# First attention: value products in halves between the score products, turned blocks through the score ring

## Chip, cores and metric

The kernel runs on one core of a Trainium2 chip. The metric is the device time of one execution in microseconds (us); of several executions the median counts. TensorE computes matrix products into PSUM (eight banks of 512 f32 columns, 128 partitions), ScalarE applies activations, VectorE reduces and combines, GpSimd does small element-wise work, and SP's queue starts most DMAs.

## What is computed

Two layers, each a gated pair of an attention and a feed-forward part. The change lies in the attention of the first layer, which is this much of the reference:

```python
# x: (4, 1024, 128), 16 heads of 8 features
q, k = _apply_rope(q, cos, sin), _apply_rope(k, cos, sin)
scores = jnp.einsum('bhsd,bhtd->bhst', q, k) * SCALE
attn = jax.nn.softmax(scores, axis=-1)
out = jnp.einsum('bhst,bhtd->bhsd', attn, v)
```

Everything else (layer norms, projections, local attention with GELU part, the second attention and the routed experts) is the same in both kernels.

## The kernel before

`split_attention` handles 16 units, each one batch row with four heads. For each unit and head there are 1024 queries and 1024 keys. Queries go in two halves of 512. A unit has 64 **steps**: half, then block of 128 keys, then head, so four steps (the four heads on one key block) make a **group**, and a unit has 16 groups.

Each step has one **score product** (`shifted_scores`, L698): keys of 128 rows against 512 queries, with the row maximum already subtracted through three extra contraction rows. It writes one of three PSUM banks used in turn (`stbank`). ScalarE takes the exponential from there into `probs` (L769), a ring of eight buffers. Once the four exponentials of a group are there, the **value products** (`values`, L708) multiply them with the values: four f32 products of 512 columns, one for each head, side by side in 32-column tiles of the array, summed over the eight key blocks of a half in PSUM bank 7. In the order of TensorE they stand after the last step of the next group. After a half, ScalarE copies bank 7 to `accs` (L762).

The row maxima must be known one half ahead. So beside the score products run **maximum products** (`max_scores`, L672): for each of the 32 pairs of head and query tile of a unit, two products of 512 keys into two neighbouring banks (`wide`, two slots of two banks in turn), one in an even step and one in the following odd step. VectorE reduces the 1024 columns of a slot to one maximum for each query (L799). They run `AHEAD` = 24 pairs ahead of the steps, so from step 16 on they belong to the next unit. Score product and maximum product of a step lie in different halves of the array's rows, and TensorE runs them at the same time (a **pair** below).

Four times a unit a slot of `wide` is used for something else. Twice the maxima, split into three bf16 parts by six small GpSimd instructions (`negate`, L607 to L617), are **turned** by a transpose (L681), copied by VectorE (L805) and sent by six DMAs of SP's queue into the extra rows of the queries (`rows`, L638). Twice the finished `accs` are turned by four f32 transposes (**outputs**, L688), and VectorE forms reciprocal (L810) and product (L812) from PSUM. These jobs stand in one numbered list with the maxima (`plan`): a slot is taken when VectorE has finished the job two before (`slot_free`), and VectorE works the list off in order.

```python
    def slot_free(eng, base, n):
        if not isinstance(base, int) or base + n >= 2:
            eng.wait_ge(s_jobdone, base + (n - 1))
```

A score product waits until the exponential of three steps before is done (`st_free`). Every engine works its instructions off in the order written. Units 1 to 14 run in a loop over two units.

Of the kernel before, what the change touches and what calls it, by code (L numbers as in the profile page):

```python
# [13 lines left out]
P = 128  # L14
# [459 lines left out]
def split_attention(nc, sem, arena, bank, identb, identf, qk_rows, v_rows, out_rows):  # L474
# [11 lines left out]
    RING = 2 * heads  # L486
# [3 lines left out]
    FIRST = AHEAD + 1  # L490
    JOBS = WIDE + 4
    extra = {heads + 3: ("out", 1), LAG + heads: ("turn", 1), HALF + heads + 3: ("out", 0), LAG + HALF + heads: ("turn", 0)}

    def plan(first, last):

        jobs = []
        for step in range(STEPS):
            if step % 2 == 0:
                if step < LAG:
                    jobs.append((step, "max", AHEAD + step // 2))  # L500
                elif not last:
                    jobs.append((step, "next", (step - LAG) // 2))
            elif step in extra or step - 1 in extra:
                which = extra[step] if step in extra else extra[step - 1]
                if not (first and which == ("out", 1)) and not (last and which == ("turn", 0)):
                    jobs.append((step, *which))
        return [(step, n + first, kind, which) for n, (step, kind, which) in enumerate(jobs)]

    def id_of(kind, which, last=False):
        return next(n for _, n, k, w in plan(False, last) if (k, w) == (kind, which))  # L510
# [17 lines left out]
    accs = arena.f32(N)  # L528
    rden = arena.f32(2, CT * heads)
# [13 lines left out]
    s_acc = sem(name + "_acc")  # L543
    s_chain = sem(name + "_chain")
    NL = 4 * len(RUNS) + 1
    ROWS = 2 * MR

    def wide(n):

        return bank.run(2 * (n % 2), 2)  # L550

    def stbank(n):

        return bank[4 + n % 3]

    acc = bank[7]
    CHAIN = 2

    def st_free(eng, base, n, before):

        if n >= 3:
            eng.wait_ge(s_exp, base + (n - 2))
        elif before:
            eng.wait_ge(s_exp, base + (1 - before + max(j for j in range(before) if j % 3 == n % 3)))

    def slot_free(eng, base, n):

        if not isinstance(base, int) or base + n >= 2:
            eng.wait_ge(s_jobdone, base + (n - 1))

    def job_base(u):

        return u * JOBS + (FIRST - 1)
# [5 lines left out]
    with nc.Block() as block:  # L579
# [17 lines left out]
        def _(pool):  # L597
# [21 lines left out]
            negate(0, 0, HT)  # L619
            negate(1, 1, job_base(0) + next(n for _, n, k, w in plan(True, False) if (k, w) == ("max", WIDE - 1)) + 1)  # L620
            with pool.Fori(0, UNITS - 1) as v:
                negate(2 * v + 2, 0, job_base(v) + id_of("next", HT - 1) + 1)
                negate(2 * v + 3, 1, job_base(v + 1) + id_of("max", WIDE - 1) + 1)

        @block.sync
        def _(sp):
# [4 lines left out]
            def rows(s, half, done):  # L631

                sp.wait_ge(s_jobdone, done)
# [7 lines left out]
            def unit(u, s, following):  # L641

                if following:
                    sp.wait_ge(s_exp, u * STEPS)
                    load(sp, u + 1, 1 - s, 0)
                    load(sp, u + 1, 1 - s, 1)
                    sp.wait_ge(s_pv, u * GROUPS)
                    load_values(u + 1, 1 - s)
                rows(s, 1, job_base(u) + id_of("turn", 1, not following) + 1)
                if following:  # L650
                    rows(1 - s, 0, job_base(u) + id_of("turn", 0) + 1)
# [3 lines left out]
            rows(0, 0, HT + 2 + 1)  # L655
            sp.wait_ge(s_cleared_later, 1)
            unit(0, 0, True)
            with sp.Fori(0, UNITS // 2 - 1) as i:
                unit(2 * i + 1, 1, True)
                unit(2 * i + 2, 0, True)  # L660
            unit(UNITS - 1, 1, False)
# [3 lines left out]
        def _(pe):  # L665
            def max_scores(s, k, n, keys, wait):
# [3 lines left out]
                if keys == 0:  # L670
                    wait()
                ins = nc.tensor.matmul(wide(n)[:, CW * keys:CW * (keys + 1)],  # L672
# [5 lines left out]
            def max_transpose(u, half, n, wait):  # L678
                pe.wait_ge(s_parts, 2 * u + half + 1)
                wait()  # L680
                nc.tensor.transpose(wide(n)[:, 0:P // 2].bitcast(BF16), maxall, identb).then_inc(s_job, 1)  # L681

            def outputs(u, half, n, wait):

                pe.wait_ge(s_acc, 2 * u + half + 1)
                wait()
                for t in range(CT):
                    last = nc.tensor.transpose(wide(n)[:, P * t:P * (t + 1)],  # L688
                                               accs[:, CW * half + P * t:CW * half + P * (t + 1)], identf)
                last.then_inc(s_job, 1)  # L690

            def shifted_scores(u, s, step, first):
# [3 lines left out]
                st_free(pe, STEPS * u, step, 0 if first else STEPS)  # L696
                rows = slice(RT * r, RT * r + KP + MR)
                nc.tensor.matmul(stbank(step), K[s][rows, c // CT, hp, P * (c % CT):P * (c % CT + 1)], Q[s][rows, half, hp, :],  # L698
                                 start=True, stop=True).then_inc(s_st, 1)

            def values(u, s, g, first):

                half, c = divmod(g, TB)
                pe.wait_ge(s_exp, STEPS * u + heads * (g + 1))
                if c == 0 and not (first and half == 0):
                    pe.wait_ge(s_acc, 2 * u + half)
# [6 lines left out]
            def unit(u, s, first=False, last=False):  # L713
                base = job_base(u)
                jobs = plan(first, last)
                for step in range(STEPS):
                    if step % HALF == 0:
                        pe.wait_ge(s_rows[s][step // HALF], arrived(ROWS, u, s))
# [1880 lines left out]
```

## Time and profile before

| what | value |
|---|---|
| median of 3 runs | 2796.5 us (2794.53 to 2796.93) |
| profiled execution, its own time | 2792.84 us |
| its span, first to last instruction | 2791.1 us |
| TensorE, VectorE, ScalarE, GpSimd busy | 81%, 61%, 53%, 25% of the span |
| mean granted TensorE clock | 0.918 |
| first attention, steps of the 16 units | about 179 to 895 us |

The profile's busy shares are means over stages with different limits. The rows that carry the argument are therefore taken from the stage that the change touches, as windows, groups of instructions by line, and the timeline. A group's "idle before" is the time that its engine sat idle just ahead of its instructions, with what ended the wait behind the arrow. Durations of neighbouring instructions of one engine can overlap a little, so starts are compared rather than durations added.

### The profile page before, as it was taken

Reading aid. Unit: us, or ns where it says so; the run is one execution under the profiler, and the core shown is the slowest. Engines: PE = TensorE matmul, PEld = TensorE weight load, DVE = VectorE, ACT = ScalarE, POOL = GpSimd, SP = SyncE. Lnnn points to the kernel's source line nnn. Section 1 sums busy time; section 2 is a strip of 40 time slices with the busy share of each in tenths; the row PEclk is TensorE's granted clock in tenths of the full one; section 3 lists DMA queues with packets and bytes.
Section 4 is the critical chain, followed back from the end, with each engine's and each line's share of the span. In section 5 each row is a group of like instructions: output and inputs, shape, how many; then the busy total and the mean of one; then the engine's idle time right before and its main releaser. Section 6 shows DMA issues by size and latency. Waiting matters only on the chain. (4 is left out here: it accounts for less than half of the span.)

```text
span 2791.1 us, 54047 instructions
## 1 busy us (share of the span) xinstructions
PE 2268.4 (81%) x16148; PEld 1011.4 (36%) x16148; DVE 1712.2 (61%) x2729; ACT 1469.8 (53%) x2900; POOL 703.0 (25%) x782
## 2 busy tenths in 40 slices
PE   4379888888886899968699969562479999999995
PEld 2112222222221477745367745341243333333333
DVE  5489888888883677735677736463035555555542
ACT  1237777777776577632477643451224444444452
POOL 2100000000000777821677731101300000000025
PEclk8669999999999899989899989785679999999997
DMA  4511010101101122212222212585331221211113
GB/s 134 158 39 39 20 39 20 39 26 33 32 27 43 39 54 52 53 48 72 71 54 52 53 47 69 139 215 151 98 98 46 61 60 32 59 60 52 39 40 83
DMA packets 228983, 177.50 MB, mean 64 GB/s; under 512 B 59195, under 2 KB 201461, under 8 KB 228597
## 3 DMA queue, kind: packets, MB, share of 16 engines
q1 hardware_dynamic: 219736, 165.87, 21.6%
q10 hardware_dynamic: 7068, 5.95, 0.8%
q0 software_dynamic: 2048, 4.20, 0.6%
q8 instruction: 51, 0.84, 0.1%
q14 instruction: 80, 0.65, 0.1%
HBM read 99.31 MB, written 58.73 MB: 57 GB/s over the span
## 5 line engine op out<-in xcount | busy, mean ns | idle before, releaser
L799 DVE TENSOR_REDUCE arena<-banks 128x1 f32<-128x1024 f32 x512 | 606.8, 1221 | 87.1 <-PE banks L672 74.5
L769 ACT ACTIVATE arena<-banks 128x512 f32<-128x512 f32 x1024 | 535.7, 603 | 197.7 <-PE banks L698 197.4
L408 DVE TENSOR_REDUCE arena<-banks 128x1 f32<-128x512 f32 x512 | 343.4, 691 | 266.4 <-PE banks L289 266.3
L385 ACT ACTIVATE arena<-banks 128x512 f32<-128x512 f32 x512 | 301.3, 598 | 347.7 <-PE banks L312 344.9
L672 PE MATMUL banks<-arena 48*128 48x512 bf16 x1024 | 341.3, 399 | 63.0 <-DMA arena<-qk 36.1
L698 PE MATMUL banks<-arena 51*128 51x512 bf16 x1024 | 317.7, 387 | 57.6 <-ACT arena L769 55.5
L312 PE MATMUL banks<-arena 96*128 96x512 bf16 (+1 forms) x1024 | 307.5, 384 | 1.9 <-DMA arena<-arena 1.9
L708 PE MATMUL banks<-arena 128*32 128x512 f32 x2048 | 276.2, 612 | 0.1
L323 PE MATMUL banks<-arena 128*64 128x512 f32 x1024 | 275.9, 617 | 0.0
L289 PE MATMUL banks<-arena 96*128 96x512 bf16 x512 | 199.9, 392 | 24.6 <-DMA arena<-qk 15.4
L698 PEld LDWEIGHTS banks<-arena 51*128 51x128 bf16 x1024 | 77.6, 94 | 375.4 <-ACT arena L769 343.9
L1291 POOL TENSOR_TENSOR arena<-arena 128x16 f32<-128x16 f32 x64 | 186.3, 2911 | 69.1 <-DVE arena L1495 68.1
L607 POOL TENSOR_TENSOR arena<-arena 128x16 f32<-128x16 f32 x32 | 7.0, 218 | 665.8 <-DVE arena L799 665.8
L312 PEld LDWEIGHTS banks<-arena 96*128 96x128 bf16 (+1 forms) x1024 | 77.7, 97 | 265.1 <-ACT arena L385 168.0
L1285 POOL TENSOR_TENSOR arena<-arena 128x1024 f32<-128x1024 f32 x64 | 151.2, 2362 | 57.9 <-issue 46.4
L231 POOL TENSOR_TENSOR arena<-arena 128x8 f32<-128x8 f32 x32 | 6.4, 201 | 591.4 <-DVE arena L416 591.4
L1321 PE MATMUL banks<-arena 128*128 128x512 f32 x256 | 129.9, 632 | 14.9 <-DVE arena L1515 10.0
L1460 ACT ACTIVATE arena<-banks,arena 128x128 f32<-128x128 f32 x512 | 139.7, 402 | 0.4 <-DVE arena L1521 0.4
L1295 POOL TENSOR_TENSOR arena<-arena 128x1024 f32<-128x1024 f32 x64 | 121.8, 1903 | 19.1 <-PE banks L1338 17.5
L672 PEld LDWEIGHTS banks<-arena 48*128 48x128 bf16 x1024 | 76.1, 94 | 138.4 <-DVE arena L799 93.7
L1474 ACT ACTIVATE arena<-banks 128x512 f32<-128x512 f32 x64 | 38.3, 598 | 143.6 <-PE banks L1393 143.6
L1384 PEld LDWEIGHTS banks<-arena 128*64 128x64 f32 x2048 | 70.4, 137 | 96.3 <-issue 91.6
(223 smaller groups left out, 3339.0 us busy)
## 6 DMA issues: line engine op xcount, KB each, us to landing
arena<-qk SPq DMA_DIRECT2D x186, 128.0 KB
arena<-arena SPq DMA_DIRECT2D x128, 132.0 KB, 2.3
v<-arena SPq DMA_DIRECT2D x64, 256.0 KB, 3.5
arena<-v SPq DMA_DIRECT2D x32, 512.0 KB
qk<-arena SPq DMA_DIRECT2D x64, 192.0 KB, 2.9
stream<-arena SPq DMA_DIRECT2D x24, 256.0 KB, 2.3
arena<-qk SPq DMA_DIRECT2D x62, 96.0 KB
arena<-arena SPq DMA_DIRECT2D x288, 2.0 KB
```

The source lines that it names most:

```text
L289: nc.tensor.matmul(sbank(n), Q[s][0:KP, 0, half, h, P * t:P * (t + 1)], K[s][0:KP, 0, h, CW * keys:CW * (keys + 1)], start=True, stop=True ...
L312: last = nc.tensor.matmul(stbank(step), K[s][0:rows, st, h, P * c:P * (c + 1)], Q[s][0:rows, st, half, h, :], start=(st == 0), stop=(st == ...
L323: last = nc.tensor.matmul(acc[half][M * h:M * (h + 1), :], V[s][:, c, M * h:M * (h + 1)], probs[:, (heads * g + h) % RING, :], start=(c == ...
L385: nc.scalar.activation(probs[:, n % RING, :], stbank(n), ACT.Exp, scale=scale).then_inc(s_exp, 1)
L408: nc.vector.tensor_reduce(halfmax[:, pair, k % 2:k % 2 + 1], sbank(n), AX.X, ALU.max)\
L672: ins = nc.tensor.matmul(wide(n)[:, CW * keys:CW * (keys + 1)], Q[s][RT * r:RT * r + KP, half, hp, P * t:P * (t + 1)], K[s][RT * r:RT * r ...
L698: nc.tensor.matmul(stbank(step), K[s][rows, c // CT, hp, P * (c % CT):P * (c % CT + 1)], Q[s][rows, half, hp, :], start=True, stop=True).t ...
L708: last = nc.tensor.matmul(acc[M * h:M * (h + 1), :], V[s][:, c, M * h:M * (h + 1)], probs[:, (heads * g + h) % RING, :], start=(c == 0), s ...
L769: nc.scalar.activation(probs[:, n % RING, :], stbank(n), ACT.Exp, scale=scale)\
L799: nc.vector.tensor_reduce(rowmax[half][:, at:at + 1], wide(n), AX.X, ALU.max).then_inc(s_jobdone, 1)
L1285: nc.gpsimd.tensor_tensor(rot, t1, t2, ALU.add).then_inc(s["rot"], 1)
L1291: nc.gpsimd.tensor_tensor(rnorm, clipped, power, ALU.pow).then_inc(s["rn"], 1)
```

## The change

The value products of a group are issued in two parts of 256 columns each: part 0 in the step 4g+6, part 1 in the step 4g+8, both between the score products and each right behind the first product of that step. The ring `probs` grows from 8 to 16 buffers. The turned maxima and the turned outputs leave the slots of `wide`: they become entries in the order of the score banks (`entries`, `stbank`), at steps 8, 20, 40 and 52, are copied out of PSUM by ScalarE, and VectorE forms the outputs from a copy in SBUF (`turned`). The slots of `wide` hold maxima only. Waits and semaphore counts follow. The core of the diff:

```diff
-    RING = 2 * heads
+    RING = 4 * heads
...
-    extra = {heads + 3: ("out", 1), LAG + heads: ("turn", 1), HALF + heads + 3: ("out", 0), LAG + HALF + heads: ("turn", 0)}
+    beside = {2 * heads: ("out", 1), LAG + heads: ("turn", 1), HALF + 2 * heads: ("out", 0), HALF + LAG + heads: ("turn", 0)}
+    TURNS = STEPS + len(beside)
+
+    def entries(first, last):
+
+        list_ = [("turn", 0)] if first else []
         for step in range(STEPS):
...
+            list_.append(("step", step))
+            if step in beside and not (first and beside[step] == ("out", 1)) and not (last and beside[step] == ("turn", 0)):
+                list_.append(beside[step])
+        return list_
...
-    def slot_free(eng, base, n):
-
-        if not isinstance(base, int) or base + n >= 2:
-            eng.wait_ge(s_jobdone, base + (n - 1))
...
+    def ring_free(eng, u, e, first):
+
+        if e >= 3:
+            eng.wait_ge(s_exp, TURNS * u + (e - 2))
...
             def rows(s, half, done):
 
-                sp.wait_ge(s_jobdone, done)
+                sp.wait_ge(s_exp, done)
...
-                nc.tensor.transpose(wide(n)[:, 0:P // 2].bitcast(BF16), maxall, identb).then_inc(s_job, 1)
+                nc.tensor.transpose(stbank(e)[:, 0:P // 2].bitcast(BF16), maxall, identb).then_inc(s_st, 1)
...
-                for h in range(heads):
-                    last = nc.tensor.matmul(acc[M * h:M * (h + 1), :], V[s][:, c, M * h:M * (h + 1)],
-                                            probs[:, (heads * g + h) % RING, :],
-                                            start=(c == 0), stop=(c == TB - 1), tile_position=(0, M * h))
-                last.then_inc(s_pv, 1)
+                cols = slice(CW // 2 * part, CW // 2 * (part + 1))
+                for h in range(heads):
+                    ins = nc.tensor.matmul(acc[M * h:M * (h + 1), cols], V[s][:, c, M * h:M * (h + 1)],
+                                           probs[:, (heads * g + h) % RING, cols],
+                                           start=(c == 0 and part == 0), stop=(c == TB - 1 and part == 1), tile_position=(0, M * h))
+                ins.then_inc(s_pv, 1)
...
+                    shifted_scores(s, which, e)
...
+                    k = AHEAD + which // 2
+                    if k < WIDE:
+                        max_scores(u, s, k, which % 2)
+                    elif not last:
+                        max_scores(u + 1, 1 - s, k - WIDE, which % 2)
+                    g, at = divmod(which - 6, heads)
+                    if at % 2 == 0:
+                        part = at // 2
+                        if g >= 0:
+                            values(u, s, g, part, first, last)
...
+                    nc.scalar.activation(maxrows[which], stbank(e)[:, 0:P // 2].bitcast(BF16), ACT.Copy).then_inc(s_exp, 1)
...
+                    nc.scalar.activation(turned[:, CW * which:CW * (which + 1)], stbank(e), ACT.Copy).then_inc(s_exp, 1)
...
-                nc.vector.tensor_copy(maxrows[half], wide(n)[:, 0:P // 2].bitcast(BF16)).then_inc(s_jobdone, 1)
```

On TensorE, in the first unit, a group without a turned block reads before (L698 score product, L672 maximum product, L708 value products, which appear as 4 tiles of 32x512):

```order
L698 MATMUL banks<-arena 128x512
L672 MATMUL banks<-arena 128x512
L698 MATMUL banks<-arena 128x512
L672 MATMUL banks<-arena 128x512
L698 MATMUL banks<-arena 128x512
L672 MATMUL banks<-arena 128x512
L698 MATMUL banks<-arena 128x512
L672 MATMUL banks<-arena 128x512
L708 MATMUL banks<-arena 32x512 x4
```

The same place on TensorE of the changed kernel, where L690 is the score product, L667 the maximum product and L702 a part of the value products:

```order
L690 MATMUL banks<-arena 128x512
L667 MATMUL banks<-arena 128x512
L702 MATMUL banks<-arena 32x256 x4
L690 MATMUL banks<-arena 128x512
L667 MATMUL banks<-arena 128x512
L690 MATMUL banks<-arena 128x512
L667 MATMUL banks<-arena 128x512
L702 MATMUL banks<-arena 32x256 x4
L690 MATMUL banks<-arena 128x512
L667 MATMUL banks<-arena 128x512
```

The value products, one block of four before, are two blocks now, and each stands between the two maximum products that fill one slot.

At a turned output TensorE reads before, in the first unit (L688 the four transposes):

```order
L672 MATMUL banks<-arena 128x512
L698 MATMUL banks<-arena 128x512
L672 MATMUL banks<-arena 128x512
L688 MATMUL banks<-arena 128x128 x4
L708 MATMUL banks<-arena 32x512 x4
L698 MATMUL banks<-arena 128x512
L672 MATMUL banks<-arena 128x512
```

The transposes stand behind the second maximum product of a slot and ahead of the value products. A turned output on TensorE of the changed kernel (L681 the four transposes; first unit, step 40 and what follows it):

```order
L690 MATMUL banks<-arena 128x512
L667 MATMUL banks<-arena 128x512
L702 MATMUL banks<-arena 32x256 x4
L681 MATMUL banks<-arena 128x128 x4
L690 MATMUL banks<-arena 128x512
L667 MATMUL banks<-arena 128x512
```

The transposes now stand between the two maximum products of a slot, behind a half of the value products; the turned maxima at steps 20 and 52 (L675) stand likewise.

## Rows read from the trace of the kernel before

**Rows 1.** Windows, stage of the first attention: us, busy by engine, clock, DMA

```profile
250.00:860.00 610.00, 526.43 (x3627) 134.54 (x3623) 532.21 (x519) 465.37 (x898) 35.06 (x162) 0.99 0.10 29
860.00:895.00 35.00, 26.84 (x169) 6.50 (x169) 2.80 (x7) 26.89 (x53) 1.30 (x6) 1.00 0.01 1
```

**Rows 2.** Groups of instructions by line, 250 to 850: busy, mean ns, idle before

```profile
L799 DVE TENSOR_REDUCE arena<-banks 128x1 f32<-128x1024 f32 x429 | 508.9, 1221 | 72.0 <-PE banks L672 60.2
L769 ACT ACTIVATE arena<-banks 128x512 f32<-128x512 f32 x856 | 447.9, 603 | 142.2 <-PE banks L698 142.2
```

**Rows 3.** Timeline, one group of four score products, starts and durations

```profile
409.10 1.07 PE L708 MATMUL banks<-arena 128*32 128x512 f32 x8
410.10 0.39 PE L698 MATMUL banks<-arena 51*128 51x512 bf16 x1
410.60 2.06 ACT L769 ACTIVATE arena<-banks 128x512 f32<-128x512 f32 x4 [0.41 <-PE banks L698]
411.25 0.39 PE L698 MATMUL banks<-arena 51*128 51x512 bf16 x1 [0.15 <-ACT arena L769]
411.57 1.06 PE L708 MATMUL banks<-arena 128*32 128x512 f32 x8
```

**Rows 4.** Timeline of TensorE, last unit, VectorE without work

```profile
870.07 1.06 PE L708 MATMUL banks<-arena 128*32 128x512 f32 x8
872.54 1.06 PE L708 MATMUL banks<-arena 128*32 128x512 f32 x8
```

**Rows 5.** Timeline of VectorE, before the score products begin

```profile
159.36 12.96 DVE L799 TENSOR_REDUCE arena<-banks 128x1 f32<-128x1024 f32 x11
```

**Rows 6.** Timeline of VectorE in the loop over two units

```profile
360.70 0.25 DVE L810 RECIPROCAL arena<-banks 128x16 f32<-128x16 f32 x1
361.11 0.29 DVE L812 TENSOR_TENSOR arena<-banks,arena 128x128 f32 x1 [0.16 <-DVE arena L810]
370.52 0.21 DVE L805 COPY arena<-banks 128x128 bf16<-128x128 bf16 x1
371.31 1.23 DVE L799 TENSOR_REDUCE arena<-banks 128x1 f32<-128x1024 f32 x1 [0.57 <-PE banks L672]
449.83 0.25 DVE L810 RECIPROCAL arena<-banks 128x16 f32<-128x16 f32 x1
```

**Rows 7.** Timeline of ScalarE where the loop over two units turns

```profile
444.91 2.06 ACT L769 ACTIVATE arena<-banks 128x512 f32<-128x512 f32 x4 [1.69 <-PE banks L698]
```

**Rows 8.** Timeline, maximum products on TensorE and the reductions of VectorE

```profile
421.51 0.59 PE L672 MATMUL banks<-arena 48*128 48x512 bf16 x2
421.95 4.83 DVE L799 TENSOR_REDUCE arena<-banks 128x1 f32<-128x1024 f32 x4 [0.31 <-PE banks L672]
424.36 0.39 PE L672 MATMUL banks<-arena 48*128 48x512 bf16 x1
```

**Rows 9.** Lines by source: durations ns min/median/max, 256 and 512 columns

```profile
L1913 PE MATMUL banks<-arena x64: 379/379/797, 1779.6 to 1900.9; 128*128 128x256 f32 x64
L708 PE MATMUL banks<-arena x1720: 592/617/1059, 249.5 to 849.1; 128*32 128x512 f32 x192
```

**Rows 10.** Timeline of TensorE at a turned output and at turned maxima

```profile
425.70 0.66 PE L688 MATMUL banks<-arena 128*128 128x128 f32 x4 [0.41 <-DVE arena L799]
426.29 1.06 PE L708 MATMUL banks<-arena 128*32 128x512 f32 x8
413.31 0.23 PE L681 MATMUL banks<-arena 128*128 128x128 bf16 x1
413.47 0.39 PE L698 MATMUL banks<-arena 51*128 51x512 bf16 x1
```

**Rows 11.** Timeline of GpSimd and of SP's queue at turned maxima

```profile
410.73 0.22 POOL L607 TENSOR_TENSOR arena<-arena 128x16 f32<-128x16 f32 x1 [20.32 <-DVE arena L799]
412.21 0.22 POOL L617 TENSOR_TENSOR arena<-arena 128x16 bf16<-128x16 f32 x1
414.63 4.07 SPq L638 DMA_DIRECT2D arena<-arena  x6
```

More of the change, by code:

```diff
@@ L528, in split_attention @@
     accs = arena.f32(N)
+    turned = arena.f32(N)
     rden = arena.f32(2, CT * heads)
@@ new lines, in collect, with unit @@
+            def collect(u, half):
+                act.wait_ge(s_pv, 2 * (GROUPS * u + TB * (half + 1)))
+                nc.scalar.activation(accs[:, CW * half:CW * (half + 1)], acc, ACT.Copy).then_inc(s_acc, 1)
+            def unit(u, s, first=False, last=False):
+                for e, (kind, which) in enumerate(entries(first, last)):
+                    entry(u, s, e, kind, which, first)
+                    if (kind, which) == ("step", heads) and not first:
+                        collect(u - 1, 1)
+                    if (kind, which) == ("step", HALF + heads):
+                        collect(u, 0)
@@ L776, in _ @@
             act.wait_ge(s_cleared, 2)
             load(act, 0, 0, 1)
-            unit(0, first=True)
-            unit(1, second=True)
+            unit(0, 0, first=True)
             with act.Fori(0, UNITS // 2 - 1) as i:
-                unit(2 * i + 2)
-                unit(2 * i + 3)
-            outputs(UNITS - 1, 1, True)
+                unit(2 * i + 1, 1)
+                unit(2 * i + 2, 0)
+            unit(UNITS - 1, 1, last=True)
+            collect(UNITS - 1, 1)
+            entry(UNITS - 1, 1, len(entries(False, True)), "out", 1, False)
@@ L813, in outputs @@
                     dst.rearrange("p a t (h d) -> p (a t) h d", d=hd), out[:, :, :, 0:hd],
-                    rd.unsqueeze(3).broadcast_to([P, CT, heads, hd]), ALU.mult).then_inc(s_jobdone, 1)
-            def unit(u, s, first=False, last=False):
-                base = job_base(u)
-                for _, n, kind, which in plan(first, last):
-                    dve.wait_ge(s_job, base + n + 1)
-                    if kind in ("max", "next"):
-                        maxima(u if kind == "max" else u + 1, which, n)
-                    elif kind == "turn":
-                        of = u + 1 - which
-                        rows(of, s if which else 1 - s, which, n, not (first and which))
-                    else:
-                        outputs(u - which, which, n)
@@ L828, in _, with unit @@
-            n = 0
-            for k in range(AHEAD):
-                dve.wait_ge(s_job, n + 1)
-                maxima(0, k, n)
-                n += 1
-                if k == HT + 1:
-                    dve.wait_ge(s_job, n + 1)
-                    rows(0, 0, 0, n, False)
-                    n += 1
-            unit(0, 0, first=True)
+                    rd.unsqueeze(3).broadcast_to([P, CT, heads, hd]), ALU.mult).then_inc(s_norm, 1)
+            def unit(u, first=False, last=False):
+                for step in range(0, STEPS, 2):
+                    k = AHEAD + step // 2
+                    if k < WIDE:
+                        maxima(u, k)
+                    elif not last:
+                        maxima(u + 1, k - WIDE)
+                    if step == 3 * heads and not first:
+                        outputs(u - 1, 1, TURNS * u + number("out", 1) + 1)
+                    if step == HALF + 3 * heads:
+                        outputs(u, 0, TURNS * u + number("out", 0, first, last) + 1)
@@ L846, in _ @@
-            dve.wait_ge(s_job, job_base(UNITS - 1) + n + 1)
-            outputs(UNITS - 1, 1, n)
+            unit(UNITS - 1, last=True)
+            outputs(UNITS - 1, 1, TURNS * (UNITS - 1) + len(entries(False, True)) + 1)
     arena.at = mark
```

209 lines of the change are left out of this document (94 added, 115 removed).

## The prediction

> **What bounds the kernel now.** First come the windows of the first attention's stage [rows 1]. With 532.21 of 610.00 us VectorE is the busiest engine, and TensorE's granted clock is 0.99, so the higher level (2.4 GHz) almost throughout. The second row is the last unit, where no reductions are left. The groups by line [rows 2] say where VectorE's work is: 429 reductions of 1221 ns, with 72.0 us of idle time before them. In 600 us that is one reduction each 1.40 us. How fast could they follow each other? Where nothing else ran, eleven took 12.96 us [rows 5]: (12.96 - 1.22) / 10 = 1.174 us from start to start, 2.35 for the two of a group.
>
> The timeline of one group [rows 3] shows what it really takes. Value products start at 409.10, the next pair at 410.10 (1.00 later). ScalarE starts 0.50 after that (410.60), and its first exponential lets the fourth score product start at 411.25, 0.65 later. The next value products follow at 411.57, after 0.32. The sum is 2.47 us, a closed loop: with three score banks, the fourth score product waits for the first exponential, and the exponential waits behind the whole block of value products. That this loop, not VectorE, sets the pace is seen in the last unit, where VectorE has nothing to do: 870.07 to 872.54 is 2.47 us again [rows 4].
>
> On top come the four turned blocks of a unit. From the reciprocal at 360.70 to that at 449.83 [rows 6] the loop over two units takes 89.13 us. Its 32 groups account for 32 x 2.47 = 79.04, and 10.09 is left. Where the loop turns, ScalarE idles 1.69 us instead of 0.41 [rows 3, 7], so 1.28 is the loop's own. The other 8.81 are four outputs and four turned maxima, 2.20 for one of each. One sees one of them on VectorE: 0.57 us idle after the copy of turned maxima [rows 6], because the turned block keeps the next maxima from being made early.
>
> **The change, part by part.** There are 15 x 16 + 4 = 244 groups with maximum products, and 12 in the last unit without; 30 of the 32 pairs of turned blocks lie among the former.
>
> *Value products in two blocks.* A block costs, from its start to the next pair, 1.00 us now [rows 3]. Of that, 2 x 2 x 512 columns at 2.4 GHz would be 0.853, if each of a product's two records makes two passes; this is an estimate, but a record of 256 columns is 592 - 379 = 213 ns shorter than one of 512 [rows 9], which is just 2 x 256 / 2.4. So a half block is 1.00 - 2 x 0.213 = 0.57 us to the next pair. The other change of array shape costs 0.32 - 0.21 = 0.11 ahead of the block, as a pair alone streams 512 / 2.4 = 0.213. TensorE's sum for a group is then 2 x (0.32 + 0.57) + 2 x 0.215 = 2.21 us, where it was 0.32 + 1.00 + 3 x 0.215 = 1.97: longer, but under the pace.
>
> The old loop is broken by this. An exponential starts 0.50 after its score product and frees the bank 0.65 later; the exponentials follow each other at 2.06 / 4 = 0.52 [rows 3], so three banks leave 3 x 0.52 - 1.15 = 0.4 us of play, about what a half block takes out. ScalarE alone would then need 2.06 a group, and TensorE with 2.21 is the limit in the last unit. That gives 12 x (2.47 - 2.21) = 3 us.
>
> Where maximum products run, another loop takes over. A slot's first product waits for the reduction that frees it, and it starts when that ends: 424.36 is the end of the reduction that began at about 421.95 + 1.20, after 1.22 [rows 8]. Behind it now stands a half block, so the slot's second product comes 0.32 + 0.57 = 0.89 later instead of 0.22. The reduction starts 0.44 after the second product (421.51 to 421.95) and takes 1.22. The loop is 0.89 + 0.44 + 1.22 + 0.01 = **2.56 us a group**, for either slot, against VectorE's 2.35 and the 2.47 of now. A group gets 0.09 longer: 244 x 0.09 = **+22 us**.
>
> What does the second half block cost by a rule? By the rows, entry and exit of a block cost 0.11 + 0.15, and there are two blocks a group instead of one. The Trainium skill, TensorEngine Tiling (Array Packing), section Key Properties, says that changing the tiling mode, not just the tile, drains TensorE; it speaks against this change, and the trace agrees with its 0.26 us a block. If a half block came without a drain, the slot's loop would be 0.64 + 0.44 + 1.23 = 2.31, VectorE's 2.35 would be the pace, and this term would be 244 x (2.35 - 2.47) = -29 us instead of +22.
>
> *Turned blocks through the score ring.* Before, one of each cost 2.20. Now the output's four transposes stand in a slot's loop and delay it by 0.59 (425.70 to 426.29) [rows 10]. Reciprocal and product stay on VectorE, about 0.66 from 360.70 to where the next reduction could follow (361.11 + 0.25) [rows 6], less its play of 2.56 - 2.35 = 0.21 in that group, 0.45. Their source is SBUF instead of PSUM; the rows have no such case, and I take them as equal (at most 0.25 less or more). The turned maxima delay by 0.16 (413.31 to 413.47), taken as 0.20 for a further change of shape [rows 10]; VectorE's copy of 0.21 is gone. The sum is 1.24, against 2.20: 30 x -0.96 = **-29 us**. The ends: 0.8 if VectorE's part and the transposes overlap (-42), 1.7 if the ring stalls TensorE besides (-15).
>
> ScalarE gets four more copies a unit, of at most 0.6 each (an exponential of 512 columns is 603 ns [rows 2]), 2.4 in 16 x 2.56 = 41 us, beside 64 x 0.52 = 33. That lies within its idle time, 142.2 us in 600 [rows 2], so nothing. If the cover were gone it would be 2.4 x 15 = 36 us.
>
> *Waits and queues.* The turned maxima must be split by GpSimd before TensorE reaches step 20. The last reduction of a half starts 0.44 after its product in step 15, ends 1.22 later, and the six GpSimd instructions go from 410.73 to 412.43 [rows 11], so 0.44 + 1.22 + 1.70 = 3.4 us in all. Five steps plus a half block are about 3.8. It fits by 0.4; if not, the lateness is that of one slot, once a half. SP's queue waits for ScalarE's copy and then issues six DMAs in 4.07 us [rows 11]. The rows are needed at step 32, some 6.8 us after the turn (3 x 2.56 - 0.9); the copy is done about 0.8 after it, so 6.8 - 0.8 - 4.07 = 1.9 us are left for the last DMA to land. Before, the issues ended at 418.70 [rows 11] and step 32 began one pair ahead of 421.51 [rows 8], so 2.6 us were left. I take nothing, with up to 0.4 a half as the bad end (+12 us).
>
> *The end.* After the last value products ScalarE's copy stands between transposes and VectorE: +0.6, and one more half block, so +1 us.
>
> **Sum:** +22 - 29 - 3 + 1 = **-9 us**. Against the profiled execution's own 2792.84 us this is 2783.8. That execution is 3.7 us under the median of 2796.5 shown; against the median it is **2787.5 us**, and I predict that.
>
> **The rivals.** 0.2% (5.6 us) is about what a measurement of this kernel can tell from no change. The sum is a small difference of two large terms, so the group's length decides: each 0.01 us is 2.4 us in all, and the change breaks even at 2.60.
>
> *A, the slot's loop is shorter than the sum of its parts.* VectorE then sets the pace, at 2.35 to 2.47: 22 to 51 us less than my sum, so 2736 to 2766, 2751 as the middle. For it speaks that weights may be loaded ahead while a pair streams; against it that the entry of 0.32 and the exit of 1.00 were the same in each group I read [rows 3].
>
> *B, slower: the half block is longer than half the streaming.* Its place is between the two maximum products of a slot, and its price is the fixed part of 0.26, if each block's exit grows because eight short products with their own weights must be issued. At 0.71 instead of 0.57 the group is 2.70, and the time 244 x 0.14 = 34 us over mine: 2821. It decides from a half block of 0.61 on. Against it: the 0.57 follows from measured rows, if the difference of widths holds in a tiled array too.
>
> *C, the ring of three banks stalls at the turned blocks.* TensorE waits for a score bank behind a copy, or at step 32 for the maxima's rows. By 0.5 us a half this is 30 x 0.5 = +15: 2802.
>
> *D, the change does not break the old loop.* The last unit's groups would stay at 2.47 and the others at 2.56 or more. I count it in B.
>
> **Chances:** my forecast (group 2.52 to 2.60, time 2778 to 2797) 0.40; A 0.25; B with D 0.25; C 0.10. Faster by over 0.2% (below 2790.9): all of A and 0.27 of my own case, 0.52. Within 0.2% (to 2802.1): the other 0.13 of my own, 0.04 of B, 0.01 of C, 0.18. Slower: the rest of B and C, 0.30. The range reaches into A down to a group of 2.41 (2787.5 - 0.15 x 244 = 2751) and into B up to 2.67 (2814), which leaves out about 0.1 on each side.
>
> **What would show it.** In the changed profile a half block followed by a pair 0.57 later, first and second maximum product of a slot 0.89 apart, a group of 2.56 us with VectorE idle about 0.2 in each, and 2.2 in the last unit. The loop over two units should be 32 x 2.56 + 4 x 1.24 + 1.28 = 88.2 us against 89.13. A reduction each 1.18 without idle time would show A, a half block over 0.61 B, TensorE's waits on ScalarE or on DMA at steps 8, 20 and 32 C. I would be wrong in mechanism if VectorE's reductions had no idle time ended by the maximum products.

## The result and the profile after

| what | before | after |
|---|---|---|
| median of 20 runs each, us | 2796.89 (2793.87 to 2809.41) | 2807.25 (2801.1 to 2814.67) |
| ratio | | 1.003 (95%: 1.002 to 1.004) |
| profiled execution, its span | 2792.84, 2791.1 | 2810.31, 2808.5 |
| mean granted TensorE clock | 0.918 | 0.915 |

The change makes the kernel slower, by 10.4 us between the medians. The profiled execution of after is 3.1 us over its median and that of before 4.1 under its own, so the two traces stand 17.4 us apart; that is the difference which the rows have to explain.

The windows of the stage in the kernel after come first (columns as in [rows 1]):

```profile
250.00:860.00 610.00, 584.97 (x5187) 169.43 (x5186) 519.80 (x474) 484.12 (x923) 33.77 (x156) 0.97 0.10 30
398.00:423.00 25.00, 22.25 (x189) 5.81 (x183) 17.72 (x17) 16.98 (x34) 0.83 (x4) 0.86 0.18 57
372.00:397.00 25.00, 24.69 (x224) 7.14 (x221) 22.32 (x23) 20.57 (x40) 1.30 (x6) 1.00 0.01 2
```

In the same 610 us VectorE now gets through 474 instructions instead of 519, partly because four copies a loop are gone, partly because the stage is slower. The second and third rows show that the loss isn't even: of two stretches of 25 us one runs at a clock of 1.00, and the other, in which TensorE's loop over two units turns, at 0.86.

The groups by line of the kernel after, 250 to 850, answer to [rows 2]:

```profile
L814 DVE TENSOR_REDUCE arena<-banks 128x1 f32<-128x1024 f32 x414 | 501.8, 1223 | 84.9 <-PE banks L667 64.8
L763 ACT ACTIVATE arena<-banks 128x512 f32<-128x512 f32 x828 | 447.2, 597 | 109.8 <-PE banks L690 107.4
L690 PE MATMUL banks<-arena 51*128 51x512 bf16 x828 | 261.7, 393 | 17.3 <-issue 17.3
```

414 reductions instead of 429. The last row was the surprise: TensorE stands 17.3 us at score products and waits for nothing that the profile shows ("issue").

The timeline of the kernel after, a steady stretch and then the turn of the loop (weight loads left out):

```profile
401.28 0.39 PE L667 MATMUL banks<-arena 48*128 48x512 bf16 x1
401.59 0.64 PE L702 MATMUL banks<-arena 128*32 128x256 f32 x8
...
402.17 0.39 PE L690 MATMUL banks<-arena 51*128 51x512 bf16 x1
402.17 0.39 PE L667 MATMUL banks<-arena 48*128 48x512 bf16 x1
...
403.90 0.39 PE L667 MATMUL banks<-arena 48*128 48x512 bf16 x1
...
406.13 0.39 PE L690 MATMUL banks<-arena 51*128 51x512 bf16 x1
...
409.24 0.38 PE L690 MATMUL banks<-arena 51*128 51x512 bf16 x1 [2.72 <-issue]
...
410.24 0.60 PE L690 MATMUL banks<-arena 51*128 51x512 bf16 x1
...
410.92 1.22 DVE L814 TENSOR_REDUCE arena<-banks 128x1 f32<-128x1024 f32 x1 [3.11 <-PE banks L667]
411.21 1.08 PE L702 MATMUL banks<-arena 128*32 128x256 f32 x8
...
412.90 1.23 DVE L814 TENSOR_REDUCE arena<-banks 128x1 f32<-128x1024 f32 x1 [0.76 <-PE banks L667]
```

From 401.28 to 403.90 is one group, 2.62 us. From the slot's first product to its second it is 0.89 (401.28 to 402.17), and from the half block to the pair 0.58. Then, from the pair at 406.13 to the next score product, 3.11 us pass, and what follows runs at the lower level (granted clock 0.50 from 411 to 417, 1.00 from 401 to 406): score products of 0.60 instead of 0.39, a half block of 1.08 instead of 0.64, and reductions 1.98 apart (410.92 to 412.90) instead of 1.31. TensorE is back at its higher level with the half block at 417.12, of 0.64.

VectorE of the kernel after, two halves of a unit, and ahead of them one with the turn:

```profile
300.98 0.24 DVE L820 RECIPROCAL arena<-arena 128x16 f32<-128x16 f32 x1
329.42 0.24 DVE L820 RECIPROCAL arena<-arena 128x16 f32<-128x16 f32 x1
351.44 0.24 DVE L820 RECIPROCAL arena<-arena 128x16 f32<-128x16 f32 x1
354.67 13.03 DVE L814 TENSOR_REDUCE arena<-banks 128x1 f32<-128x1024 f32 x10 [0.27 <-PE banks L667]
373.45 0.24 DVE L820 RECIPROCAL arena<-arena 128x16 f32<-128x16 f32 x1
395.47 0.24 DVE L820 RECIPROCAL arena<-arena 128x16 f32<-128x16 f32 x1
422.51 0.24 DVE L820 RECIPROCAL arena<-arena 128x16 f32<-128x16 f32 x1
```

Ten reductions in 13.03 us are (13.03 - 1.22) / 9 = 1.312 from start to start, 2.62 a group. A half takes 22.02, or 28.44 and 27.04 with the turn. From 329.42 to 422.51 the loop takes 93.09 us, where it took 89.13 [rows 6].

**Where the 17.4 us are.** Groups and turned blocks cancel almost: without a turn a half is 22.02 = 8 x 2.62 + 1.05, and before it was 21.85 to 22.13 inside the loop, about 22.0. The six turns cost after 6.4, 5.0, 6.5, 4.3, 4.1 and 4.2 us over a plain half, 30.5 in all. Before, a half with a turn took 1.1 to 2.5 more, with another 1.3 in the half behind it at two of them, about 12 in all. (The turns are six, not seven as some expectations below have it: the loop has seven passes.) The turns are thus 18.6 of the +20.5 between the reciprocals at 206.95 and 855.32 before (648.4) and those at 213.03 and 881.94 after (668.9). Another 1.5 are three halves behind the first reciprocal of before (21.60, 21.39 and 21.61), where ScalarE's code is still written out and a group takes 2.39 us.

The reciprocals don't mark the same step in both kernels: 40 score products stand ahead of the first one before and 49 after. So what lies outside this stretch is read from the score products. Between their first ones there is hardly a difference (179.04 and 179.12). The first and the last score product of the last unit are in the kernel before:

```profile
849.91 0.37 PE L698 MATMUL banks<-arena 51*128 51x512 bf16 x1 [0.17 <-ACT arena L769]
...
890.26 0.39 PE L698 MATMUL banks<-arena 51*128 51x512 bf16 x1 [0.55 <-ACT arena L769]
```

In the kernel after:

```profile
870.90 0.37 PE L690 MATMUL banks<-arena 51*128 51x512 bf16 x1
...
908.62 0.39 PE L690 MATMUL banks<-arena 51*128 51x512 bf16 x1
```

The kernel after is 21.0 us late where the last unit begins and 18.4 at its last score product, so that unit wins 2.6. At the last reciprocal it is 18.6 (894.26 and 912.87).

Instruction fetches fit the turns. The DMA queues of the kernel after, 250 to 850 (packets, MB, share):

```profile
q8 instruction: 57, 0.93, 0.6%
```

The same of the kernel before:

```profile
q8 instruction: 3, 0.05, 0.0%
```

The code of the loop over two units is read once before and once more in each pass after: 54 packets more, 9 a pass. They don't come all at the turn. The kernel after from 322 to 404:

```profile
q8 instruction: 7, 0.11, 0.6%
```

And from 404 to 411, around the gap:

```profile
q8 instruction: 2, 0.03, 1.7%
```

Seven packets come one by one in 82 us without a gap on TensorE, and two in the 7 us around the turn.

### The profile page after: what moved, and what is told of

Read it like the earlier page. It is cut to its first block and busy times, and to the rows that moved or that the text cites. A ratio compares the mean times of both kernels' runs of the same rounds, so it can differ in the third digit from the quotient of the medians.

```text
span 2808.5 us, 58212 instructions
## 1 busy us (share of the span) xinstructions
PE 2353.6 (84%) x18196; PEld 1058.4 (38%) x18196; DVE 1715.4 (61%) x2697; ACT 1508.5 (54%) x2964; POOL 702.6 (25%) x782
## 3 DMA queue, kind: packets, MB, share of 16 engines
q0 software_dynamic: 2048, 4.20, 0.6%
## 5 line engine op out<-in xcount | busy, mean ns | idle before, releaser
L814 DVE TENSOR_REDUCE arena<-banks 128x1 f32<-128x1024 f32 x512 | 619.7, 1222 | 102.9 <-PE banks L667 79.4
L763 ACT ACTIVATE arena<-banks 128x512 f32<-128x512 f32 x1024 | 551.6, 597 | 132.5 <-PE banks L690 129.3
L385 ACT ACTIVATE arena<-banks 128x512 f32<-128x512 f32 x512 | 301.4, 598 | 350.0 <-PE banks L312 347.3
L667 PE MATMUL banks<-arena 48*128 48x512 bf16 x1024 | 390.5, 408 | 50.3 <-DMA arena<-qk 37.5
L702 PE MATMUL banks<-arena 128*32 128x256 f32 x4096 | 336.2, 401 | 1.6 <-ACT arena L779 0.7
L690 PE MATMUL banks<-arena 51*128 51x512 bf16 x1024 | 321.3, 394 | 17.8 <-issue 17.3
L667 PEld LDWEIGHTS banks<-arena 48*128 48x128 bf16 x1024 | 89.3, 94 | 193.5 <-DVE arena L814 144.5
L690 PEld LDWEIGHTS banks<-arena 51*128 51x128 bf16 x1024 | 65.7, 94 | 229.8 <-ACT arena L763 182.7
L702 PEld LDWEIGHTS banks<-arena 128*32 128x32 f32 x4096 | 82.0, 109 | 137.5 <-issue 122.3
L1473 ACT ACTIVATE arena<-banks 128x512 f32<-128x512 f32 x64 | 38.2, 598 | 142.6 <-PE banks L1392 142.6
```

The costliest lines, as they stand in the source:

```text
L385: nc.scalar.activation(probs[:, n % RING, :], stbank(n), ACT.Exp, scale=scale).then_inc(s_exp, 1)
L667: ins = nc.tensor.matmul(wide(k)[:, CW * keys:CW * (keys + 1)], Q[s][RT * r:RT * r + KP, half, hp, P * t:P * (t + 1)], K[s][RT * r:RT * r ...
L690: nc.tensor.matmul(stbank(e), K[s][rows, c // CT, hp, P * (c % CT):P * (c % CT + 1)], Q[s][rows, half, hp, :], start=True, stop=True).then ...
L702: ins = nc.tensor.matmul(acc[M * h:M * (h + 1), cols], V[s][:, c, M * h:M * (h + 1)], probs[:, (heads * g + h) % RING, cols], start=(c == ...
L763: nc.scalar.activation(probs[:, which % RING, :], stbank(e), ACT.Exp, scale=scale).then_inc(s_exp, 1)
L814: nc.vector.tensor_reduce(rowmax[half][:, at:at + 1], wide(k), AX.X, ALU.max).then_inc(s_jobdone, 1)
```

## Experiments

Two questions are open: what makes the turn dear, and which of the two parts of the change is worth what. "Written out" below means that the loop over two units is replaced by its seven passes for that engine. Where no lines are quoted, the halves come from VectorE's reciprocals in each kernel's timeline.

**1. The kernel before, each block issued as two half blocks back to back.** Order, ring and waits are those of before; only TensorE's code is longer.

```diff
-                for h in range(heads):
...
+                for part in range(2):
+                    cols = slice(CW // 2 * part, CW // 2 * (part + 1))
+                    for h in range(heads):
...
```

> The kernel before, with each block of value products issued as two blocks of 256 columns one right behind the other, in the old place: TensorE's order is that of before, the number of its instructions about that of the change. Theory (the longer loop body of TensorE has to be fetched again at each turn of the loop): the loop over two units goes from 89.1 us to about 93, TensorE idles about 3 us at each of 7 turns and its clock falls after it, the instruction queue q8 moves about 108 packets instead of 51, and the time is 25 to 30 us over before. Rival (the stall at the turn comes from the new order, the ring, or the loads of the next unit): no such gap, and the time within 5 us of before.

Measured: 2832.14 us (2826.46 to 2839.84), ratio 1.0121 (1.0099 to 1.0143) to before. TensorE at the turn:

```profile
408.89 0.38 PE L698 MATMUL banks<-arena 51*128 51x512 bf16 x1 [2.76 <-issue]
```

A gap of the same kind, in a kernel that has nothing of the change but the number of instructions. The whole trace shows 109 packets of instructions (before 51, after 108), and the half in which TensorE turns takes 25.8 to 26.9, where plain ones take 21.9 to 22.2. Two halves later, where the kernel before has its longer half too, it is 23.3 to 24.6. In the kernel before the half with TensorE's turn takes 22.0, so that jump cost nothing there. So neither the ring nor the order of the change makes the turn dear.

**2. The change with TensorE's loop written out.**

```diff
-            with pe.Fori(0, UNITS // 2 - 1) as i:
+            for i in range(UNITS // 2 - 1):
```

> The change with TensorE's loop over two units written out (no jump back), all other engines in their loops. Theory: the 3 us gaps and the low clock behind them are gone, q8 moves its packets ahead of need, each half of a unit takes 22.0 us throughout, and the time is 7 x 3.9 = 27 us under the change (about 2780). Rival (the gap comes from the loads of the next unit's queries and keys, which start at the same place): the gaps stay at every second unit and the time is that of the change.

Measured: 2800.46 us (2791.83 to 2808.04), ratio 1.0005 (0.999 to 1.002). The gap of TensorE is gone, though the longer code is fetched here too: 41 packets in 250 to 850, and no idle time of TensorE's products is put down to "issue". So a fetch straight ahead is hidden, and the one at the jump isn't. But only 7 us of the expected 27 are gained. ScalarE at the same place:

```profile
405.72 2.56 ACT L763 ACTIVATE arena<-banks 128x512 f32<-128x512 f32 x5 [2.22 <-PE banks L702]
```

ScalarE turns its own loop here and stands 2.22 us, with work waiting: halves with a turn take 23.4 to 25.1 instead of 22.02. My expectation left out that another engine's turn stood behind that of TensorE.

**3. The change with whole blocks of 512 columns, one a group** (at step 4g+7), so only the turned blocks in the score ring and the 16 buffers of `probs` are left of it.

```diff
-                cols = slice(CW // 2 * part, CW // 2 * (part + 1))
+                cols = slice(0, CW)
...
-                    g, at = divmod(which - 6, heads)
-                    if at % 2 == 0:
+                    g, at = divmod(which - 7, heads)
+                    if at == 0:
```

> The change with the value products as one block of 512 columns in step 4g+7, as before, and only the turned blocks through the score ring (and the ring of 16). Theory: the old loop of 2.47 us a group is back, a pair of turned blocks costs about 1.05 instead of 2.1 us, the turn of the loop is 1.3 us again; loop over two units 79.0 + 4.2 + 1.3 = 84.5 us against 89.1, time about 35 us under before (2762). Rival (the turned blocks cost the same wherever they stand, and the halves brought what was gained): loop 88 to 89 us, time that of before.

Measured: 2768.89 us (2765.96 to 2770.47), ratio 0.9894 (0.9875 to 0.9912). This part is worth 28 us, where I expected 35. Its timeline of TensorE, two value blocks:

```profile
388.17 1.07 PE L702 MATMUL banks<-arena 128*32 128x512 f32 x8
...
390.64 1.06 PE L702 MATMUL banks<-arena 128*32 128x512 f32 x8
```

And that of VectorE, ten reductions:

```profile
363.67 12.27 DVE L812 TENSOR_REDUCE arena<-banks 128x1 f32<-128x1024 f32 x10 [0.27 <-PE banks L667]
```

The group is the old 2.47. A half is 21.11 to 21.21, that is 8 x 2.47 + 1.4, so a pair of turned blocks costs 1.4 in this order and 1.05 in the change's. The group is unchanged, so the gain lies at the turned blocks; the part of the 16 buffers in it wasn't tried by itself. A half with the turn is 22.4 (once 23.3), and the trace has 51 packets of instructions, as before.

**4. The change with half blocks one step later** (behind steps 4g+7 and 4g+9), so that each stands between two slots and not between the two products of one. ScalarE's copies of bank 7 move one step as well (not shown here).

```diff
-                    g, at = divmod(which - 6, heads)
+                    g, at = divmod(which - 7, heads)
```

> The change with the half blocks one step later (behind steps 4g+7 and 4g+9), so that no block stands between the two maximum products of a slot; ScalarE's copy of bank 7 one step later too. Theory (the slot's loop of 0.89 + 0.45 + 1.22 + 0.05 us sets the group): the slot's loop falls to 1.95, VectorE's 2.35 sets the group, 244 x 0.27 = 66 us under the change (about 2741), with the gaps at the loop's turn still there. Rival (two blocks a group with their changes of shape set the pace on TensorE, or the score ring does): the group stays at 2.55 to 2.62 and the time at that of the change.

Measured: 2756.89 us (2750.62 to 2761.69), ratio 0.9846 (0.9823 to 0.9869). The timeline of TensorE:

```profile
364.83 0.64 PE L702 MATMUL banks<-arena 128*32 128x256 f32 x8
365.40 0.39 PE L690 MATMUL banks<-arena 51*128 51x512 bf16 x1
...
365.94 0.64 PE L702 MATMUL banks<-arena 128*32 128x256 f32 x8
```

The reductions of VectorE beside it:

```profile
362.76 11.41 DVE L814 TENSOR_REDUCE arena<-banks 128x1 f32<-128x1024 f32 x10 [0.18 <-PE banks L667]
```

From half block to half block it is 1.11, so TensorE's group is 2.21 or 2.22; this is its sum 2 x (0.57 + 0.32 + 0.215) in the prediction. The reductions follow each other at (11.41 - 1.22) / 9 = 1.132, so VectorE's least is at most 2.26 a group. Both engines are nearly full. The slot's loop is what cost the change 2.62. The time is 16 us above what I expected. The turns are as dear as in the change, 24.2 to 26.6 for a half of 19.9 to 20.3, with 109 packets; that was expected. But a plain half is only 1.9 shorter than 22.02, not 8 x 0.27 = 2.16: of 20.1 its eight groups at 2.26 leave 2.0 to the turned blocks, which took 1.05 in the change's order.

**5. As experiment 1, but in one of the two units of the loop only.**

```diff
+                parts = 2 if s else 1
+                for part in range(parts):
...
```

> The kernel before, with the value products as two blocks back to back in every second unit only, so that TensorE's loop body has a size between that of before and that of run e1. It brackets the size from which the loop's turn is dear. If the cost came with each instruction more, the loop would stand half way (between 89.1 and 94.7, some 92 us, q8 about 80 packets); theory (a body either still lies in the instruction memory at the turn or is fetched again): either 89 us with 51 packets or over 93 us with about 100.

Measured: 2800.59 us (2792.76 to 2811.46), ratio 0.9994 (0.997 to 1.0018). Here are TensorE's matmul and load records of one pass of the loop (PE and PEld, the first two numbers behind an x). The windows of the kernel before:

```profile
360.70:449.83 89.13, 76.51 (x536) 19.68 (x532) 78.30 (x78) 68.48 (x133) 5.20 (x24) 1.00 0.11 31
```

Of experiment 5:

```profile
363.51:453.69 90.18, 77.50 (x664) 24.09 (x660) 78.38 (x77) 68.51 (x133) 5.24 (x24) 0.98 0.11 32
```

Of experiment 1:

```profile
367.69:462.38 94.69, 79.29 (x795) 28.36 (x788) 78.31 (x77) 68.52 (x133) 5.20 (x24) 0.96 0.11 32
```

Of the kernel after:

```profile
329.42:422.51 93.09, 89.18 (x789) 25.59 (x788) 79.06 (x74) 73.62 (x141) 5.20 (x24) 0.96 0.10 31
```

With 1324 records the half with TensorE's turn takes the same 22.0 as with 1068 (4 packets of instructions in 250 to 850); with 1583 or 1577 it doesn't (56 and 57 packets). The cost isn't proportional to the length; it sets in between. (Waits and register instructions, which these records don't list, come on top in each.) The Trainium skill, Runtime: NRT & Kernel Launch, section Instruction fetch mechanics, says that a taken branch whose target lies outside the current window of two pages must wait until the target is fetched, and it puts TensorE's instruction memory at 2048 instructions, filled in blocks of 256. The fetch and the wait agree with experiment 1 and the kernel after, by 9 packets a pass and 3 us a turn. For the kernel before and experiment 5 the window of two pages doesn't hold: their passes are far longer than two blocks, and next to nothing is fetched; the measurement decides. A bound between 1324 and 1577 records, plus what they don't list, doesn't contradict the 2048.

**6. The change with TensorE's and ScalarE's loops written out.**

> The change with the loops of TensorE and of ScalarE written out. Run e2 took away TensorE's gap and left one of ScalarE (2.2 us idle at its own turn). Theory: both gaps gone, each half of a unit 22.0 us throughout, 7 x 3.0 = 21 us under e2 (about 2780). Rival (the loads of the next unit or the instruction fetch itself hold ScalarE up): the gap at every second unit stays at 2 to 3 us, time as e2.

Measured: 2782.26 us (2777.71 to 2788.05), ratio 0.9919 (0.989 to 0.9948). Nearly every half, with a former turn or without, now takes 22.02 (one takes 22.74). So of the change's 2807 us 25 are the turns of the two loops. Without them it's faster than the kernel before as it stands, but that one has turns of its own; experiment 10 makes the even comparison.

**7. Experiment 4 with both loops written out.**

> Run e4 (half blocks out of the slots) with the loops of TensorE and ScalarE written out. Theory: the groups stay at 2.22 us, the loop's turns cost nothing, 7 x 5.2 = 36 us under e4 (about 2721). Rival as in e6: 0 to 15 us under e4.

Measured: 2726.46 us (2725.06 to 2735.25), ratio 0.9727 (0.9698 to 0.9755). This is the fastest version, 70 us under before and 81 under the change, and 5 over what I expected. Experiment 6 differs from it only by the step of the half blocks (and of ScalarE's copies of bank 7) and takes 55.8 us more, 1.9 in each of 30 halves. A loop pass takes 80.58 (350.67 to 431.25). Its timeline of VectorE, one half, and the end of the pass:

```profile
350.67 0.24 DVE L820 RECIPROCAL arena<-arena 128x16 f32<-128x16 f32 x1
...
370.69 0.24 DVE L820 RECIPROCAL arena<-arena 128x16 f32<-128x16 f32 x1
...
375.06 11.50 DVE L814 TENSOR_REDUCE arena<-banks 128x1 f32<-128x1024 f32 x10 [0.27 <-PE banks L667]
...
431.25 0.24 DVE L820 RECIPROCAL arena<-arena 128x16 f32<-128x16 f32 x1
```

**8. Experiment 3 with ScalarE's loop written out.**

> Run e3 (whole blocks, turned blocks through the ring) with ScalarE's loop written out, TensorE's body being short enough. Theory: the 1.2 us at each turn are ScalarE's own and go, 7 x 1.2 = 8 us under e3 (about 2760). Rival (they are TensorE's or VectorE's): as e3, 2769.

Measured: 2743.9 us (2741.7 to 2746.46), ratio 0.9785 (0.9757 to 0.9812): 25 us under experiment 3, where I expected 8. A score product and the exponential that waits for it:

```profile
402.04 0.39 PE L690 MATMUL banks<-arena 51*128 51x512 bf16 x1
...
402.46 0.60 ACT L761 ACTIVATE arena<-banks 128x512 f32<-128x512 f32 x1 [0.78 <-PE banks L690]
```

0.42 us from start to start, where it was 0.50 [rows 3]. With whole blocks this step stands in the loop that sets the pace, so a half shrinks from 21.11 to 21.21 to 20.64 to 20.74. In experiment 6 it stands in no such loop, and the half stayed 22.02. That the constant in the wait is the reason, where the loop has to form it in a register, is argued and was not tried by itself.

**9. Experiment 1 with TensorE's loop written out.**

> Run e1 (before, each block issued as two back to back) with TensorE's loop written out. It tells whether e1 lost by the jump back or by having more instructions. Theory (the jump): 7 turns of some 4 us less, halves of 22.0 us, time that of before or up to 5 us over it (2798 to 2803). Rival (more instructions on TensorE cost in themselves): it stays at 2832.

Measured: 2801.42 us (2793.55 to 2811.72), ratio 1.0016 (0.9999 to 1.0033). The same blocks and even more code, and 31 us less than experiment 1: it's the jump back, not the number of instructions. Halves with a turn still take 23.3 to 24.3, which again is ScalarE's part.

**10. The kernel before with ScalarE's loop written out.**

> The kernel before with ScalarE's loop written out and nothing else. Theory: the 1.2 us at each turn were ScalarE's and go (8 us), and without the register instruction ahead of each wait the exponential starts 0.42 instead of 0.50 us after its score product, so the group falls from 2.47 to 2.40 and the whole gains 200 x 0.07 = 14 us more: about 2776. Rival (e8's extra gain came with the ring of score banks): 2790.

Measured: 2772.43 us (2770.1 to 2776.49), ratio 0.9916 (0.9899 to 0.9932). The pair of rows is nearly that of experiment 8, 0.43 from start to start:

```profile
409.29 0.39 PE L698 MATMUL banks<-arena 51*128 51x512 bf16 x1
...
409.72 1.57 ACT L769 ACTIVATE arena<-banks 128x512 f32<-128x512 f32 x3 [0.33 <-PE banks L698]
```

Halves alternate between 21.38 and 21.54 throughout, and none shows a turn. So the turn of before [rows 7] was ScalarE's alone, and in the loop each group of before carried 0.08 us besides.

This is the kernel to hold against experiment 6, the change without turns. A plain half takes 21.38 to 21.54 here and 22.02 there, and the ratios to before are 0.9916 (0.9899 to 0.9932) and 0.9919 (0.989 to 0.9948). So with the turns gone from both, the change shows no gain over the kernel before either.

## Why the prediction was wrong

I predicted 2787.5 us, faster by 9, with 2778 to 2797 for my own case; it is 2807.25, slower by 10.4.

- **The step that failed: the turn of the loop taken as unchanged**, the 1.28 in "32 x 2.56 + 4 x 1.24 + 1.28 = 88.2". I took 1.28 from one place of the kernel before and didn't ask what sets it; it was ScalarE's turn, and TensorE's own cost nothing yet. The change adds 256 matmul records and as many load records to a pass (1068 records to 1577), and the turn went to between 4.1 and 6.5 us, +19 in all over the six turns. In the sum of the forecast the turn had no term at all. Of the 5.0 at the turn shown, 2.7 are the gap, and three reductions 1.98 behind the one before instead of 1.31 are 2.0 more, with TensorE at its lower level. No rival held this. Experiments 1, 2, 5, 6 and 9 show it.
- **The slot's loop** was the right mechanism: VectorE waits for maximum products in each group, and experiment 4 takes the loop away and with it 0.36 us a group (2.62 to 2.26), of which the turned blocks give a third back. Its size was 2.62 instead of 2.56. The parts 0.89 and 1.22 hold, while the reduction starts 0.46 after the second product instead of 0.44, and the product 0.05 behind the reduction instead of 0.01 [rows 8]. Against 2.47 this is 244 x 0.15 = +37 instead of +22.
- **Half block 0.57**: 0.57 to 0.58, so rival B is out, and with groups under 2.47 in the last unit D too. The entry and exit of 0.26 us is paid in full by each of the two blocks, as taken; experiment 4's 2.21 on TensorE contains it twice.
- **The turned blocks** cost 1.05 for one of each instead of 1.24, against 2.20: -35 instead of -29. Experiment 3 alone shows that part as a gain of 28 us. The errors in these two large terms, +15 and -6, cancel in part.
- **The last unit** wins 2.6 us where I had 3, but that is luck: in its second half the groups are 1.96, not 2.21. ScalarE there, in the timeline of the kernel after:

```profile
898.25 11.39 ACT L763 ACTIVATE arena<-banks 128x512 f32<-128x512 f32 x23
```

  ScalarE has no idle time there: (11.39 - 0.60) / 22 = 0.49 an exponential, 1.96 for four. I had divided the 2.06 of a run of four by 4, though each run ends with a full 0.60. On TensorE two score products without maxima stand in one entry of 0.41 ahead of the next half block, shorter than my 0.32 + 0.215. Alone that would be about -6. Most of the rest went to waits that my sum put at nothing:

```profile
885.56 0.22 PE L675 MATMUL banks<-arena 128*128 128x128 bf16 x1 [0.94 <-POOL arena L605]
...
891.59 0.39 PE L690 MATMUL banks<-arena 51*128 51x512 bf16 x1 [0.59 <-DMA arena<-arena]
```

  TensorE stands 0.94 us for GpSimd's last instruction at the turned maxima and 0.59 for the DMAs of the rows at step 32, and another 0.68 for ScalarE's copy of bank 7.
- **VectorE's floor of 2.35** was wrong, though nothing in the change rests on it. The gain of rival A was priced too low: the eleven reductions of [rows 5] were taken as VectorE's own rate, and experiment 4 has them at 1.132.
- **The group of before** was 2.47 only where ScalarE runs in its loop; in unit 0, written out, it was 2.39. My 244 x 2.47 took one place for all. The last unit of [rows 4] is no second place: in the kernel before ScalarE's loop covers units 2 to 15 (in the kernel after 1 to 14, as TensorE's does), so that unit still stands in it. This is also why TensorE and ScalarE turn in the same half of the kernel after.
- **Queues**: rival C is out for the loop. The waits of TensorE's products of 250 to 850 in the kernel after (total, times, longest) are only these two:

```profile
PE banks L690 <- issue: 17.3, 6, 3.1
PE banks L667 <- DVE arena L814: 6.5, 26, 0.3
```

  Its weight loads do wait, for the copies of ScalarE and for GpSimd, at most 0.4 each:

```profile
PEld banks L690 <- ACT arena L774: 10.7, 26, 0.4
PEld banks L675 <- POOL arena L605: 10.7, 26, 0.4
```

  No product waits behind them, and with 1.05 for one of each the turned blocks are cheaper than taken. Only in the last unit does TensorE stand at step 32 for the rows, as C has it, and then once.

With the measured terms the sum is +37 - 35 + 19 - 3 = +18, against the 18.6 at the last reciprocals of the two traces.

## What to carry to other kernels

Where a change lengthens the code of a hardware loop, price its jump back: count each engine's instructions in a pass, look in the profile for instruction packets and for idle time put down to "issue", and remember that the stall also lowers TensorE's clock for what follows. A block set between the two products that fill one buffer stands in that buffer's loop; one step later it stood between two buffers, and a half of eight groups took 1.9 us less. Compare two kernels with the same loops written out in both: only then does one see that this change has no gain hidden behind its turns. Read the pace of a loop at more than one place, inside and outside the code's own loops, since the same group took 2.39 and 2.47 us.

## What the runs showed of the hardware

- TensorE's jump back cost nothing that the halves show with 1324 matmul and load records in a pass. With 1577 it cost 3 us of idle time and 9 packets of instructions a pass, and with the lower clock behind it 4.1 to 6.5 us in all. Written out, the same longer code is fetched too (41 packets in 250 to 850 of experiment 2) and costs no idle time. ScalarE's turn, with some 133 activations in a pass of the kernel before, costs 1.1 to 2.5 us there, and 1.4 to 3.1 in experiment 2.
- In the kernel after, TensorE idled until 409.24; from 410.24 to 417.12, almost 7 us, its products took the longer times of the lower level (granted clock 0.50 from 411 to 417), and then those of the higher again.
- Writing out ScalarE's loop brought the exponential 0.07 to 0.08 us closer to its score product (0.50 to 0.43 and 0.42), worth 23 to 25 us together with its turns in the two kernels in which the step stands in the loop that sets the pace (experiments 8 and 10).
